# Output projection and top-2 routing: two stages, or one pipeline over blocks of 512 tokens

## Chip, cores and metric

The kernel runs on one core of a Trainium2 chip. The metric is the device time of one execution in microseconds (us), taken as the median of several runs. TensorE is called PE here, VectorE DVE, ScalarE ACT, GpSimd POOL and SyncE SP; SP issues all the transfers (DMAs) of this kernel.

## The reference, cut to what matters

The input is 16 sequences of 256 tokens with 256 features. A mixer (a gated recurrence with 32 heads) is followed by a mixture of 8 low-rank experts, each behind a layer norm. The part that matters here lies between them:

```
Y = Y * silu(gate)                       # gate = layernorm(x) @ W_gate.T, 512 wide
x = x + Y @ W_out.T                      # 512 -> 256
h = layernorm(x)                         # the second norm
gate_logits = h @ gate_w.T               # 8 experts
topw, sel = top_k(gate_logits, 2)
topw = softmax(topw, axis=1)             # axis 1 is the 256 tokens of a sequence
x = x + experts(h, topw, sel)
```

The softmax goes over the tokens of one sequence, so a sequence's two rows of weights need the logits of all its 256 tokens, and of nothing else.

## The kernel before, in words

Tokens are laid out as 32 tiles of 128 (`TILES`), four to a block of 512 (`BLK`, `TPB`), so there are 8 blocks (`NBLK`), each holding two sequences. A matmul that must keep fp32 precision is done in three passes over high and low halves in fp32r (`three_passes`, L73 to L75), so everything that feeds a matmul is split: ACT copies the high half, DVE or POOL subtracts it to get the low half. Every engine runs its own instruction stream in order; semaphores are the only order between them.

After the mixer two stages follow each other, with a barrier of all engines between them.

`stage_mixer_out` goes over the blocks. PE projects the gate (four groups of 128 channels, six matmuls of 512 columns each, into the four banks `ps_g`), ACT takes Silu of each into `sg` (L924), POOL multiplies it into `yb`, which SP has loaded with eight DMAs a block (L872, L944), ACT and DVE split the product into `u_h` and `u_l` (L929, L957), and PE projects it one block later (48 matmuls of 256 columns, L73 to L75 into `ps_o`). DVE adds the residual into `x`, which stays whole in SBUF, and takes `bn_stats` of each tile (L964, L970); SP stores the block to `x1`. After the last block `finish_moments` turns the statistics of all 32 tiles into mean and 1/std with seven short DVE instructions, one Sqrt on ACT (L933) and a reciprocal.

`stage_route` then loads the routing and the expert weights (`weights.load`, POOL having zeroed the buffers first), and goes over the blocks again: DVE normalises (`rt_xn`, L1140), PE transposes (L1069), ACT and DVE split the result into `x2h` and `x2l` (L1117, L1152; two buffers each), SP stores both (L1041, L1044), PE computes the transposed logits into `ps_l`, ACT copies them to `lgT` (L1122), PE transposes them back, DVE copies them to `lg` (L1156). The expert weights are split by ACT (L811) and POOL (L816) between the blocks, into the SBUF of `xh` and `xl`, which nobody reads any more. When all 32 tiles are there, DVE picks the two best experts (13 instructions on 32 tiles, L1165 to L1187), PE transposes the two best logits and the one-hot masks, DVE and ACT do the softmax of all 16 sequences at once, and SP stores `hot` and `soft`. `stage_experts` reads `x2h`, `x2l`, `hot` and `soft` back from DRAM.

Of the kernel before, what the change touches and what calls it, by code (L numbers as in the profile page):

```python
# [18 lines left out]
P = 128  # L19
# [799 lines left out]
def stage_mixer_out(nc, d, keep):  # L819

    with ExitStack() as ctx:
        sc = Scope(nc, ctx, "out")
        x_sb, mean, rstd, xh, xl = (keep[n] for n in ("x", "mean", "rstd", "xh", "xl"))
        wg_h, wg_l = keep["wg_h"], keep["wg_l"]
        wo_h, wo_l = (sc.sb(n, [P, CT, DM], F32R) for n in ("wo_h", "wo_l"))
        every = (slice(None), slice(None), slice(None))
        weights = Weights(sc, "w", [("out", wo_h, wo_l, [(every, d["w_out"])])])  # L830
        st = sc.sb("st", [P, TILES, 6])
        yb = [sc.sb(f"yb{k}", [P, CT, BLK]) for k in range(2)]
        sg = [sc.sb(f"sg{ct}", [P, BLK]) for ct in range(CT)]
        u_h = [sc.sb(f"u_h{k}", [P, CT, BLK], F32R) for k in range(2)]
        u_l = [sc.sb(f"u_l{k}", [P, CT, BLK], F32R) for k in range(2)]
        ps_g = [sc.bank(f"ps_g{ct}") for ct in range(CT)]
        ps_o = [sc.bank(f"ps_o{b}") for b in range(2)]
        y_in = [sc.sem(f"y_in{k}") for k in range(2)]
        x_in = [sc.sem(f"x_in{k}") for k in range(2)]
        g_done, sg_done, u_done, uh_done, ul_done = (  # L840
            sc.sem(n) for n in ("g_done", "sg_done", "u_done", "uh_done", "ul_done"))
        o_done, x_done, stats_done, step, var_ready, root_done, rstd_done, x_out = (
            sc.sem(n) for n in ("o_done", "x_done", "stats_done", "step", "var_ready", "root_done",
                                "rstd_done", "x_out"))
        block = ctx.enter_context(nc.Block())

        def slots(eng, slot):
            for n in range(2):
                slot(n, n % 2)
            with eng.Fori(1, NBLK // 2) as q:  # L850
                for k in range(2):
                    slot(q * 2 + k, k)
            for n in range(NBLK, NBLK + 2):
                slot(n, n % 2)

        def live(n):
            return not isinstance(n, int) or 0 <= n < NBLK

        @block.sync
        def _(sp):  # L860
            weights.load(sp)
# [3 lines left out]
            def slot(n, k):  # L865
                if live(n):

                    at_least(sp, ul_done, CT * (n - 1))
                    for half in range(2):
                        rows = slice(half * GCH, (half + 1) * GCH)  # L870
                        for ct in range(CT):
                            sp.dma_start(yb[k][rows, ct, :].rearrange("p (s l) -> p s l", l=SEQ),  # L872
                                         y_view[half, :, ct, bass.ds(n * 2, 2), :]).then_inc(y_in[k], 16)
                    sp.dma_start(x_sb[:, bass.ds(n * TPB, TPB), :], x_view[:, bass.ds(n * TPB, TPB), :]
                                 ).then_inc(x_in[k], 16)
                if live(n - 2):

                    sp.wait_ge(x_done, 2 * (n - 1))
                    sp.dma_start(d["x1"][:, bass.ds((n - 2) * TPB, TPB), :],
                                 x_sb[:, bass.ds((n - 2) * TPB, TPB), :]).then_inc(x_out, 16)  # L880
# [95 lines left out]
def stage_route(nc, d, keep, expert_weights):  # L976
# [3 lines left out]
    with ExitStack() as ctx:  # L980
# [739 lines left out]
```

## Time and profile before

| | us |
|---|---|
| median of 3 runs (lowest, highest) | 2055.07 (2054.79, 2062.38) |
| the profiled execution, its own time | 2063.75 |
| its span in the profile | 2062.0 |
| PE busy over the span | 1905.9 (92%) |
| DVE busy | 1521.6 (74%) |
| POOL busy | 1228.2 (60%) |
| ACT busy | 1083.5 (53%) |

The span is cut into 40 slices on the page. The mixer fills the first 28, the two stages that the change touches lie in slices 29 to 32, and the experts fill the rest. In the page's row for the granted TensorE clock the slices of the mixer and of the experts stand at 9 (tenths of full speed), and only the slices around the two stages are lower (7). A group of instructions on one engine has a busy time, a mean, and the idle time ahead of it with what ended it.

### The profile page before, as it was taken

The page shows a single profiled execution, that of the slowest core. Times are in us where ns is not written, and L with a number is a line of the kernel's source. Part 1 is how long each engine was busy: PE and PEld are TensorE (multiplying, and loading weights), DVE is VectorE, ACT ScalarE, POOL GpSimd, SP SyncE. Part 2 cuts the span into 40 slices and gives each one's busy share as a digit, 9 for nine tenths or more (in the row PEclk, how much of TensorE's full clock was granted, in tenths as well). Part 3 has the DMA queues.
Part 4 walks back from the last instruction along what each step waited for, and adds up shares of the span by engine and source line. Part 5 has one row for each costly group of instructions (what it writes and reads, how often), then busy time and mean ns, then how long its engine had stood idle before and what let it go on. Part 6 is the DMA issues. An engine that isn't in the chain of part 4 may idle for free. (4 is left out here: it accounts for less than half of the span.)

```text
span 2062.0 us, 33808 instructions
## 1 busy us (share of the span) xinstructions
PE 1905.9 (92%) x11718; PEld 1682.1 (82%) x11718; DVE 1521.6 (74%) x2468; ACT 1083.5 (53%) x1881; POOL 1228.2 (60%) x1730
## 2 busy tenths in 40 slices
PE   3773999999999999999999999999896599999997
PEld 3772888888888888888888888888795488888886
DVE  5995778778778778778778778777456387777775
ACT  3664556566566656656556556565433243333332
POOL 2553666666666666666666666665444176666664
PEclk9886999999999999999999999999997799999998
DMA  3335334333334233333343443440656411111210
GB/s 105 122 133 159 94 73 95 87 75 85 85 78 81 86 81 74 89 85 74 88 85 73 90 85 71 71 85 14 166 158 234 126 38 60 58 59 57 60 38 21
DMA packets 138565, 180.34 MB, mean 87 GB/s; under 512 B 43665, under 2 KB 83889, under 8 KB 138417
## 3 DMA queue, kind: packets, MB, share of 16 engines
q1 hardware_dynamic: 138416, 178.44, 35.0%
q8 instruction: 84, 1.38, 0.3%
q14 instruction: 65, 0.52, 0.1%
HBM read 135.64 MB, written 42.76 MB: 87 GB/s over the span
## 5 line engine op out<-in xcount | busy, mean ns | idle before, releaser
L604 POOL TENSOR_SCALAR mix_dec<-mix_cum,c_cumT 128x256 f32<-128x256 f32 (+1 forms) x1024 | 417.3, 428 | 397.3 <-DVE mix_ps_c L770 388.9
L644 PE MATMUL mix_ps_c<-mix_bc 128*128 128x128 f32 (+1 forms) x3072 | 547.9, 271 | 1.5 <-DVE mix_m_l L779 1.1
L762 DVE TENSOR_TENSOR mix_bc<-mix_ps_p,mix_bc 128x512 fp32r<-128x512 f32 x512 | 346.8, 687 | 191.3 <-ACT mix_bc L725 124.0
L644 PEld LDWEIGHTS mix_ps_c<-mix_bc 128*128 128x128 f32 x3072 | 459.6, 190 | 19.0 <-issue 3.2
L732 ACT ACTIVATE mix_m_h<-mix_ps_c 128x384 fp32r<-128x384 f32 x512 | 249.5, 492 | 412.2 <-DVE mix_ps_c L770 411.9
L73 PE MATMUL mix_ps_p<-m_xh,mix_w_h 128*128 128x512 f32 x1024 | 400.7, 391 | 14.6 <-DVE mix_w_l L739 10.7
L74 PE MATMUL mix_ps_p<-m_xl,mix_w_h 128*128 128x512 f32 x1024 | 400.8, 391 | 0.0
L75 PE MATMUL mix_ps_p<-m_xh,mix_w_l 128*128 128x512 f32 x1024 | 400.4, 391 | 0.0
L610 POOL TENSOR_TENSOR mix_dec<-mix_dec,mix_mask 128x512 f32<-128x512 f32 x256 | 332.2, 1298 | 21.3
L770 DVE TENSOR_TENSOR mix_ps_c<-mix_ps_c,mix_dec 128x384 f32<-128x384 f32 x512 | 283.9, 560 | 66.6 <-PE mix_ps_c L644 66.0
L779 DVE TENSOR_TENSOR mix_m_l<-mix_ps_c,mix_m_h 128x384 fp32r<-128x384 f32 x512 | 274.1, 549 | 22.4 <-ACT mix_m_h L732 4.7
L657 PE MATMUL mix_ps_y<-mix_m_h,mix_vp 128*128 128x256 f32 (+1 forms) x1024 | 283.7, 277 | 1.0 <-DVE mix_m_l L779 1.0
L654 PE MATMUL mix_ps_y<-mix_m_l,mix_vp 128*64 128x256 f32 (+1 forms) x1024 | 259.1, 253 | 0.0
L1548 POOL TENSOR_TENSOR ffn_ch_f<-ffn_ch_f,ffn_wbc 128x512 f32<-128x512 f32 (+1 forms) x96 | 160.0, 1670 | 136.9 <-DVE ffn_ch_f L1617 130.3
L73 PEld LDWEIGHTS mix_ps_p<-m_xh,mix_w_h 128*128 128x128 f32 x1024 | 193.2, 189 | 47.1 <-issue 11.3
L75 PEld LDWEIGHTS mix_ps_p<-m_xh,mix_w_l 128*128 128x128 f32 x1024 | 192.8, 188 | 41.2
L74 PEld LDWEIGHTS mix_ps_p<-m_xl,mix_w_h 128*128 128x128 f32 x1024 | 193.0, 188 | 31.3
L723 ACT ACTIVATE mix_dec<-mix_dec 128x768 f32<-128x768 f32 x256 | 214.4, 838 | 5.2 <-POOL mix_dec L610 5.2
L657 PEld LDWEIGHTS mix_ps_y<-mix_m_h,mix_vp 128*128 128x128 f32 x1024 | 192.4, 188 | 11.5 <-DVE mix_m_l L779 1.2
L721 ACT ACTIVATE mix_bc<-mix_ps_p 128x512 fp32r<-128x512 f32 x256 | 153.6, 600 | 82.8 <-PE mix_ps_p L75 79.1
L725 ACT ACTIVATE mix_bc<-mix_ps_p 128x512 fp32r<-128x512 f32 x256 | 153.2, 598 | 0.1
L654 PEld LDWEIGHTS mix_ps_y<-mix_m_l,mix_vp 128*64 128x64 f32 x1024 | 139.9, 137 | 0.0
(239 smaller groups left out, 3251.4 us busy)
## 6 DMA issues: line engine op xcount, KB each, us to landing
mix_cum<-cum_scratch SPq DMA_DIRECT2D x64, 1024.0 KB, 9.2
vT_scratch<-e_vs SPq DMA_DIRECT2D x16, 512.0 KB, 3.0
val_scratch<-e_vtok SPq DMA_DIRECT2D x16, 512.0 KB, 2.7
mix_w_raw<-w_bc SPq DMA_DIRECT2D x32, 256.0 KB, 4.4
mix_vst<-val_scratch SPq DMA_DIRECT2D x128, 64.0 KB, 6.9
mix_vT<-vT_scratch SPq DMA_DIRECT2D x64, 128.0 KB, 2.9
y_scratch<-mix_yst SPq DMA_DIRECT2D x64, 128.0 KB, 2.5
out_yb<-y_scratch SPq DMA_DIRECT2D x64, 128.0 KB, 2.9
```

Source lines behind the costliest of these rows:

```text
L73: pe.matmul(out, wh, xh, start=start, stop=False, skip_group_check=skip)
L74: pe.matmul(out, wh, xl, start=False, stop=False, skip_group_check=skip)
L75: return pe.matmul(out, wl, xh, start=False, stop=stop, skip_group_check=skip)
L604: last = pool.tensor_scalar(dec[t % 3][:, s, c * SEQ:c * SEQ + w], cum[i % 3][:, j, s * SEQ + c * P:(s + 1) * SEQ], ncumT[:, tile, g * GH ...
L610: pool.tensor_tensor(tri, tri, mask[:].unsqueeze(1).unsqueeze(1).broadcast_to([P, 2, 2, P]), ALU.add).then_inc(msk_done, 1)
L644: return pe.matmul(ps_c[:, s, c * SEQ:c * SEQ + SEQ - c * P], bc[t % 2][:, keys, 0, own], bc[t % 2][:, queries, 1, seen], start=c == 1 and ...
L654: return pe.matmul(ps_y[0:GCH, seen], vp[o][:, s * CPS + c, j, 0, :], m_l[t % 2][:, s, mine], start=False, stop=(j == GH - 1 and s == 1 an ...
L657: return pe.matmul(ps_y[:, seen], vp[o][:, s * CPS + c, j, :, :].rearrange("p h q -> p (h q)"), m_h[t % 2][:, s, mine], start=(j == 0 and ...
L732: act.activation(m_h[(t - 1) % 2][:, s, :], ps_c[:, s, 0:LW], ACT.Copy).then_inc(mh_done, 1)
L762: v.tensor_tensor(bc[t % 2][:, 1, b, :], ps_p[(2 * t + b) % PB][:], f32(bc[t % 2][:, 0, b, :]), ALU.subtract).then_inc(bl_done, 1)
L770: v.tensor_tensor(ps_c[:, s, 0:LW], ps_c[:, s, 0:LW], dec[(t - 1) % 3][:, s, :], ALU.mult).then_inc(mt_done, 1)
L779: v.tensor_tensor(m_l[(t - 1) % 2][:, s, :], ps_c[:, s, 0:LW], f32(m_h[(t - 1) % 2][:, s, :]), ALU.subtract).then_inc(ml_done, 1)
```

## The change

The two stages become one, `stage_back`, with no barrier in it. All loops are written out, and slot s works on block s for the gate, on block s-1 for the output projection and the residual, on block s-2 for the norm and its transpose, and on block s-3 for the logits. The order within a slot, on each engine:

- PE: gate(s), logits(s-3), output projection(s-1), transpose of the logits(s-3), transpose of the normalised block(s-2)
- ACT: four Silu(s), Sqrt(s-2), copy of the logits(s-3), four `u_h`(s), two `x2h`(s-2)
- DVE: two `x2l`(s-3), two `u_l`(s), normalise(s-2), two `u_l`(s), residual, statistics and moments(s-1), `lg`(s-3)
- SP: eight loads of `yb`(s+1), store of `x1`(s-2), load of `x`(s), stores of `x2h` and `x2l`(s-3)

`x` is held per block in two buffers, the moments are made per block (the same seven short instructions, on 4 tiles instead of 32), `ps_g` and `sg` have two buffers instead of four, and `xn`, `x2h`, `x2l` and `lgT` one instead of two. The expert weights are loaded in slot 2 and split in slots 7 to 9 (ACT) and after the last multiplication (POOL). The two best experts and the softmax come in three parts, of blocks 0 to 3, 4 to 5 and 6 to 7: `route(0)` in slot 7, `route(1)` in slot 10, `route(2)` at the end.

The core of the diff:

```diff
-            keep["x"] = sc.sb("x1", [P, TILES, DM])
-            stage_mixer_out(nc, d, keep)
             w, items = expert_weights(keep["xh"], keep["xl"], d)
-            stage_route(nc, d, keep, items)
+            stage_back(nc, d, keep, items)
...
+        PARTS = ((0, 4), (4, 6), (6, 8))
...
+            def load_x(n):
+                k = n % 2
+                at_least(sp, xn_ready, n - 1)
+                at_least(sp, x1_out[k], 16 * (n // 2))
+                sp.dma_start(x_sb[k][:], x_view[:, n * TPB:(n + 1) * TPB, :]).then_inc(x_in[k], 16)
...
+            for s in range(LASTSTEP + 1):
+                if live(s + 1):
+                    load_y(s + 1)
+                if s == 0:
+                    load_x(1)
+                if s == 2:
+                    expert_w.load(sp)
+                if live(s - 2):
+                    m = s - 2
+                    sp.wait_ge(x_done, 2 * (m + 1))
+                    sp.dma_start(d["x1"][:, m * TPB:(m + 1) * TPB, :], x_sb[m % 2][:]).then_inc(x1_out[m % 2], 16)
+                    if live(s):
+                        load_x(s)
+                if live(s - 3):
+                    m = s - 3
+                    sp.wait_ge(hi_done, m + 1)
+                    sp.dma_start(d["x2h"][m], f32(x2h[:])).then_inc(x2_out, 16)
+                    sp.wait_ge(lo_done, m + 1)
+                    sp.dma_start(d["x2l"][m], f32(x2l[:])).then_inc(x2_out, 16)
```

On PE:

```diff
+            for s in range(LASTSTEP):
+                if live(s):
+                    gate(s)
+                if live(s - 3):
+                    logits(s - 3)
+                if s == NBLK:
+                    turn_part(0)
+                if live(s - 1):
+                    project_out(s - 1)
+                if live(s - 3):
+                    turn_logits(s - 3)
+                if live(s - 2):
+                    turn(s - 2)
```

On ACT:

```diff
+            for s in range(LASTSTEP):
+                if live(s):
                     for ct in range(CT):
+                        act.wait_ge(g_done, CT * s + ct + 1)
+                        at_least(act, u_done, CT * s + ct - 1)
+                        act.activation(sg[ct % 2][:], ps_g[ct % 2][:], ACT.Silu).then_inc(sg_done, 1)
+                if live(s - 2):
+                    act.wait_ge(var_ready, s - 1)
+                    act.activation(rstd[s % 2][:], rstd[s % 2][:], ACT.Sqrt).then_inc(root_done, 1)
+                if live(s - 3):
+                    act.wait_ge(l_done, s - 2)
+                    at_least(act, lt_done, s - 3)
+                    act.activation(lgT[:], ps_l[:], ACT.Copy).then_inc(lT_done, 1)
+                if live(s):
+                    at_least(act, o_done, 2 * (s - 1))
                     for ct in range(CT):
+                        act.wait_ge(u_done, CT * s + ct + 1)
+                        act.activation(u_h[s % 2][:, ct, :], yb[s % 2][:, ct, :], ACT.Copy).then_inc(uh_done, 1)
+                if live(s - 2):
+                    m = s - 2
+                    act.wait_ge(tr_done, m + 1)
+                    at_least(act, l_done, m)
+                    at_least(act, x2_out, 32 * m)
+                    for kt in range(KT):
+                        last = act.activation(x2h[:, kt, :], ps_t[kt][:], ACT.Copy)
+                    last.then_inc(hi_done, 1)
```

## Rows read from the trace of the kernel before

**Rows 1.** The page: its first line, and the granted TensorE clock in 40 slices.

```profile
span 2062.0 us, 33808 instructions
...
PEclk9886999999999999999999999999997799999998
```

**Rows 2.** Table of stretches: both stages, steady blocks, routing blocks, tail; columns in first row.

```profile
core 0: us, PE busy (x) PEld busy (x) DVE busy (x) ACT busy (x) POOL busy (x), PEclk, DMA share, GB/s
...
1452.40:1614.80 162.40, 127.82 (x726) 112.20 (x726) 88.94 (x162) 62.92 (x106) 69.36 (x53) 0.86 0.59 184
...
1470.70:1549.90 79.20, 79.06 (x528) 73.14 (x528) 43.12 (x72) 31.93 (x56) 36.70 (x28) 1.00 0.55 166
...
1560.20:1602.70 42.50, 32.31 (x144) 26.87 (x144) 26.55 (x52) 21.17 (x34) 19.71 (x12) 0.73 0.72 270
...
1602.70:1614.80 12.10, 1.50 (x6) 0.83 (x6) 5.89 (x18) 1.43 (x4) 0.00 (x0) 0.66 0.09 24
```

**Rows 3.** Timeline of PE: start us, duration us, engine, line, operation, tiles, count, idle before.

```profile
1476.59 0.40 PE L73 MATMUL out_ps_g<-m_xh,k_wg_h 128*128 x1
...
1482.05 0.28 PE L73 MATMUL out_ps_o<-out_wo_h,out_u_h 128*128 128x256 f32 x1
...
1576.78 0.80 PE L73 MATMUL rt_ps_l<-rt_x2h,rt_wr_h 128*128 128x512 f32 x1 [4.74 <-DVE rt_x2l L1152]
...
1577.37 0.63 PE L74 MATMUL rt_ps_l<-rt_x2l,rt_wr_h 128*128 128x512 f32 x1
...
1584.21 1.04 PE L1069 MATMUL rt_ps_t<-rt_ident,rt_xn 128*128 128x128 f32 x8
```

**Rows 4.** Timeline of ACT, both stages.

```profile
1458.79 1.06 ACT L811 ACTIVATE out_wo_h<-out_w_out 128x1024 fp32r<-128x1024 f32 x1 [11.50 <-DMA out_w_out<-w_out]
...
1459.87 1.28 ACT L924 ACT_TABLE_LOAD   x1
...
1461.16 2.07 ACT L924 ACTIVATE out_sg<-out_ps_g 128x512 f32<-128x512 f32 x4
...
1505.27 2.18 ACT L929 ACTIVATE out_u_h<-out_yb 128x512 fp32r<-128x512 f32 x4
...
1541.05 1.28 ACT L933 ACT_TABLE_LOAD   x1
...
1562.25 1.09 ACT L1117 ACTIVATE rt_x2h<-rt_ps_t 128x512 fp32r<-128x512 f32 x2 [4.67 <-PE rt_ps_t L1069]
```

**Rows 5.** Timeline of DVE, both stages.

```profile
1505.92 3.18 DVE L957 TENSOR_TENSOR out_u_l<-out_yb,out_u_h 128x512 fp32r<-128x512 f32 x4 [4.58 <-ACT out_u_h L929]
...
1563.37 1.29 DVE L1152 TENSOR_TENSOR rt_x2l<-rt_ps_t,rt_x2h 128x512 fp32r<-128x512 f32 x2 [0.34 <-ACT rt_x2h L1117]
...
1564.57 1.37 DVE L1140 TENSOR_SCALAR rt_xn<-k_x,k_mean,k_rstd 128x256 f32<-128x256 f32 x4
...
1587.71 6.00 DVE L1140 TENSOR_SCALAR rt_xn<-k_x,k_mean,k_rstd 128x256 f32<-128x256 f32 x4
...
1602.75 0.42 DVE L1165 TENSOR_REDUCE rt_best<-rt_lg 128x32 f32<-128x256 f32 x1
```

**Rows 6.** Timeline of SP's DMA issues.

```profile
1500.82 6.13 SPq L872 DMA_DIRECT2D out_yb<-y_scratch  x8
...
1555.78 0.59 SPq L806 DMA_DIRECT2D rt_w_au<-up_a  x1
...
1565.24 0.58 SPq L806 DMA_DIRECT2D rt_w_db<-down_b  x1
...
1609.75 2.73 SPq L1050 DMA_DIRECT2D hot_scratch<-rt_hotT  x4
...
1614.80 0.35 SPq L1345 DMA_DIRECT2D ffn_x2h<-x2h_scratch  x1
```

**Rows 7.** DMA issues, 1452 to 1640 us: KB each, median us from issue to landing.

```profile
k_x<-x SPq DMA_DIRECT2D x8, 512.0 KB, 4.0
...
x2l_scratch<-rt_x2l SPq DMA_DIRECT2D x8, 512.0 KB, 2.8
```

More of the change, by code:

```diff
@@ L845, in stage_mixer_out @@
-        block = ctx.enter_context(nc.Block())
[L847 to L854, printed above, removed]
+        x_sb = [sc.sb(f"x{k}", [P, TPB, DM]) for k in range(2)]
+        st = [sc.sb(f"st{k}", [P, TPB, 6]) for k in range(2)]
+        mean, rstd = ([sc.sb(f"{n}{k}", [P, TPB]) for k in range(2)] for n in ("mean", "rstd"))
@@ L856, in live @@
         def live(n):
-            return not isinstance(n, int) or 0 <= n < NBLK
+            return 0 <= n < NBLK
         @block.sync
         def _(sp):
-            weights.load(sp)
             y_view = d["y"].rearrange("(c f s) r l -> f r c s l", c=CT, f=2)
             x_view = d["x"].rearrange("s (c p) d -> p (s c) d", p=P)
[L865 to L880, printed above, removed]
@@ L881, in _, with load_y @@
-            slots(sp, slot)
-            sp.wait_ge(x_out, 16 * NBLK)
+            def load_y(n):
+                k = n % 2
+                at_least(sp, ul_done, CT * (n - 1))
+                for half in range(2):
+                    rows = slice(half * GCH, (half + 1) * GCH)
+                    for ct in range(CT):
+                        sp.dma_start(yb[k][rows, ct, :].rearrange("p (s l) -> p s l", l=SEQ),
+                                     y_view[half, :, ct, n * 2:n * 2 + 2, :]).then_inc(y_in[k], 16)
@@ L912, in _, with gate @@
-            slots(pe, slot)
+            def gate(n):
+                cols = slice(n * BLK, (n + 1) * BLK)
+                for ct in range(CT):
+                    at_least(pe, sg_done, CT * n + ct - 1)
+                    for kt in range(KT):
+                        last = three_passes(pe, ps_g[ct % 2][:], wg_h[:, kt, ct * P:(ct + 1) * P],
+                                            wg_l[:, kt, ct * P:(ct + 1) * P], xh[:, kt, cols], xl[:, kt, cols],
+                                            kt == 0, kt == KT - 1)
+                    last.then_inc(g_done, 1)
@@ new lines, in _, with low, normalise @@
+            out_w.split_lo(v)
+            route_w.split_lo(v)
+            def low(s, ct):
+                v.wait_ge(uh_done, CT * s + ct + 1)
+                v.tensor_tensor(u_l[s % 2][:, ct, :], yb[s % 2][:, ct, :], f32(u_h[s % 2][:, ct, :]), ALU.subtract
+                                ).then_inc(ul_done, 1)
+            def normalise(m):
+                k = m % 2
+                v.wait_ge(root_done, m + 1)
+                v.reciprocal(rstd[k][:], rstd[k][:]).then_inc(rstd_done, 1)
+                v.wait_ge(rstd_done, m + 1)
+                at_least(v, tr_done, m)
+                for q in range(TPB):
+                    last = v.tensor_scalar(xn[:, q, :], x_sb[k][:, q, :], mean[k][:, q:q + 1], rstd[k][:, q:q + 1],
+                                           ALU.subtract, ALU.mult)
+                last.then_inc(xn_ready, 1)
@@ L1201 @@
+            highest(1)
+            share(1)
+            route(2)
+            highest(2)
+            share(2)
 EXPERT_WEIGHTS = (("au", [KT, P]), ("ag", [KT, P]), ("wu", [KT, HP]), ("wg", [KT, FULL * P]), ("bu", [HP]), ("bg", [HP]),
```

519 lines of the change are left out of this document (239 added, 280 removed).

## The prediction

> **What bounds the kernel now.** I read the page first: the granted TensorE clock stands near its full 2.4 GHz over the mixer and the experts and is lower only around the two stages that are touched [rows 1]. The table of stretches then prices these: from the mixer's barrier (1452.4) to SP's first load for the experts (1614.80, in rows 6) they take 162.4 us, of which PE is busy 127.8 [rows 2]. What follows that load is the same code, so the change is worth whatever it does to these 162.4 us. They are: a start of 18; 79.2 us in which the gate and the output projection run with no gap at full clock, so PE is the bound; some 10 of norm, barrier and first loads; 42.5 us of routing blocks at a clock of 0.73, where PE waits for the other engines; and a tail of 12.1 in which almost nothing is busy [rows 2].
>
> In the timeline of PE the 24 matmuls of one gate take 5.46 (1476.59 to 1482.05), 1.37 a group of six [rows 3]. The 79.2 us hold six gates and eight projections, so a projection costs (79.2 - 6 x 5.46) / 8 = 5.8. Logits are six such matmuls, 1.37; eight transposes 1.04, four half of that [rows 3].
>
> **What the change can save, and why PE won't bound it.** A full slot has 5.46 + 1.37 + 5.8 + 0.52 + 1.04 = 14.2 us of PE, eight slots' worth 114. With nothing in the way the 10 us between the stages and the gaps of the routing blocks would go. But the slot closes two loops through in-order queues.
>
> *The tables.* Silu and Sqrt now alternate, so each slot has two table loads. One takes 1.28 us, and the next ACT instruction starts 0.01 later [rows 4]. The load comes right behind the instruction before it, not behind the wait of its own (at 1541.05, long before the Sqrt) [rows 4]. The load for Sqrt lies beside PE's work. The one for Silu stands behind `x2h`, which needs the transpose, PE's last work of the slot: `x2h` 1.09, load 1.28, Silu 0.52 [rows 4] make about 3.3 with latencies, where PE has 2.73 of work before it needs one of the two `ps_g` banks back. So PE stalls 0.6, and a slot is 14.8. The Trainium skill's page "ScalarE: Activation LUTs" ("What ACT_TABLE_LOAD costs") adds a drain of about 1.38 us to each load, 2.66 in all; by it two loads would add 2.8 to a slot. No gap of that kind stands between the load and the Silu here.
>
> *The stores.* This is the step I take as deciding. SP runs `load_x(s)` ahead of the stores of `x2h` and `x2l`(s-3), and `load_x(s)` waits for `xn_ready` of block s-2, which comes late in slot s. ACT's `x2h`(s-2) waits until both stores have landed, since there is one buffer. Behind that wait on ACT stand the table load and the Silus of the next slot, and behind them the gate on PE. I call "mark" the moment at which PE starts the third gate group of a slot, the first that needs a Silu of the same slot. From mark to mark:
> - two gate groups 2.7, last Silu 0.6, with latencies 3.5
> - table load 1.28, Sqrt of four columns (no such row; between 0 and 0.5 I take 0.2): 5.0
> - copy of the logits and the first `u_h`, 0.55 each: 6.1
> - two `u_l` 1.4 (3.18 for four [rows 5], one of those beside POOL), reciprocal 0.2, four normalisations 1.37 [rows 5]: 9.1
> - SP: load of `x`, then the two stores. The bounds are 0.8 of issuing plus a lone store's 2.8, and a load's 4.0 plus twice a store's own 2.8 [rows 7]: 3.6 to 9.6. The routing blocks moved 270 GB/s at a DMA share of 0.72, so 375 at full share [rows 2], or 1.4 us for 512 KB. 4.0 + 2 x 1.4 is 6.8, but the row's 4.0 has the load queued behind `yb` loads; I take 6.0: 15.1
> - `x2h`, table load, Silu: 18.1
>
> That is over 14.8, so PE waits some 4 us a slot, and the clock comes in: after an idle time of 4.74 the matmuls took 0.63 instead of 0.39, a pace of 0.43 instead of 0.23 [rows 3], the level of 1.2 GHz. Twelve matmuls of the loop at that pace are 2.4 more, none at all is 0; I take 1.8. A slot becomes **19.9**. The DVE work (`x2l` 1.29, `u_l` 3.2, normalise 1.6, residual and moments about 3.9) is 10, POOL's 5.4: neither binds. The seven short moment instructions, now 56 instead of 7, lie in the idle time of DVE while ACT goes through its four Silus.
>
> **The walk,** in us from the stage's start (1452.4).
> - *Start.* `w_out` is now issued behind eight `yb` loads (6.13 [rows 6]) and POOL's zeroing of the expert buffers is moved here, beside those loads. Before, ACT got `w_out` at 6.4 and finished the first Silu at about 9.4 [rows 4]; `w_out` lands some 4 later, so the first mark is at 13.4. Slot 1's is at 21.3 (the chain of `u` through the two `sg` buffers), slot 2's at 32.5 (a gate and a projection), slot 3's at 45.2 (a projection and a transpose more, and the first Silu load).
> - *Slot 3.* SP can start `yb`(3) when `u_l` of block 1 is done (28.1), 6.1, and then issues 15 expert loads, 10.0 us from first to last [rows 6]: 44.2. Nobody waits for these weights, but `load_x` also waits for the `x1` store of its buffer to land, which is issued just before it and queued behind them: 47.6. Then 6.5 for `load_x(2)` and `yb`(4), another `x1` store's landing of some 4, and only at 58.1 `load_x(3)` and the first stores of `x2`. They land at 64.1, so the next mark is at 67.2, 22.0 after the last.
> - *Slots 4 to 7.* Three times 19.9: the mark of slot 7 is at 126.9.
> - *Drain.* From that mark: `x2`(4) has landed at 17.4, `x2h`(5) is done at 18.5, four weight splits on ACT go ahead of the Sqrt for block 6 (about 3.4). `route(0)` on DVE, 13 instructions between 0.2 and 0.42 [rows 5], about 3.8, delays the residual(6) and with it `x2l`(5): 21.7. Logits(5) at low clock 24.3, projection(7) 32.0, transpose(6) 33.3, `x2h`(6) 34.6, table load and Exp of part 0 36.5, `share(0)` ahead of `x2l`(6) on DVE 38.4, logits(6) 41.0, transpose(7) 44.3, `x2h`(7) 45.6, `x2l`(7) 46.9, logits(7) 49, back in `lg` 50.7. The normalisations of blocks 6 and 7 lie beside POOL's splitting, where four took 6.00 instead of 1.37 [rows 5]. Then part 1's softmax 52.7, `route(2)` 3.0, transposes, Exp, shares 57.4, three stores 1.6 (0.68 each for `hot` [rows 6]), landing and barrier 2.3: 61.3. Before, the tail from the last logits on was 12.1 [rows 2]; now 10.6, since parts 1 and 2 follow each other.
>
> Sum: 126.9 + 61.3 = 188.2 against 162.4, **25.8 us slower**. The saved barrier and the 10 us between the stages are in it. On the profiled execution's 2063.75 (span 2062.0 and 1.75 around it) that is 2089.6. This execution lies 8.7 above the median of 2055.07, and the difference is the same wherever an execution lies, so I predict 2055.07 + 25.8 = 2080.9.
>
> **Rivals.**
> - *PE bound, not slower.* If `x2`(s-3) lands before the transpose(s-2) ends, a slot is 14.8. The mark of slot 7 comes at 45.2 + 4 x 14.8 = 104.4 and the drain is 2.4 shorter: 163.3, so 0.9 slower, 2056; with the drain at full clock and no contention with POOL, up to 8 less, 2048. It decides once the x load and the stores together land within 6.0 - (18.1 - 14.8) = 2.7 us. The one store of 2.8 [rows 7] speaks against it. Chance 0.18, of which 0.07 is under 2044.8.
> - *Short landing.* Stores overlap the load of `x` and land in 3.6, the clock holds: a slot is 15.7, slot 3 2.4 shorter, drain 2.4 shorter: 45.2 + 19.6 + 47.1 + 58.9 = 170.8, 8.4 slower, 2063.5. Chance 0.13, range 2058 to 2069.
> - *Longer loop.* Landing in 9.6 with `yb` and `x1` in the queue, or each of the loop's two table loads followed by a pause as long as itself (2 x 1.28), and the low clock all through: a slot is 23 to 24, slot 3 and the drain 3 longer each: 194 + 10 = 204, 42 slower, 2097. The Trainium skill's drain, above, would be such a pause; the traces show none so far. Chance 0.16.
> - *Forecast,* 2068 to 2092: 0.53.
>
> The range that holds 8 of 10 goes from 2054 to 2100. A difference under 0.5% (10.3 us) can't be told from none. Faster: 0.08 (the first rival's share and 0.01 for what I have missed). Same: 0.21 (rest of the first, most of the second). Slower: 0.71.
>
> **What would show it.** In the changed profile: ACT's `x2h` idle for some 4 us ahead of it with the store of `x2l` as releaser, from slot 3 to 7; PE idle ahead of the gate's third group, released by Silu; starts of the gates about 20 us apart (14.8 says the first rival, 16 the second, 23 the third); clock of about 0.8 there. Fifteen table loads in the stage, each 1.28. The first Silu at about 13 from the stage's start; SP's first expert load at about 188. Wrong would be: gates 15 us apart, or a drain under 50.

## The result, and the profile after

The changed kernel takes 2097.4 us in the median (2092.3 to 2099.5, four runs), the kernel before 2055.6 in the same session; the ratio is 1.019, 95% interval 1.016 to 1.022, so it is slower by some 40 us. The profiled execution took 2098.28, 34.5 more than the one of before (2063.75). The page's two lines that answer to [rows 1]:

```profile
span 2096.5 us, 33503 instructions
...
PEclk9885999999999999999999999998978699999998
```

The table of stretches of the kernel after, from the first instruction of the new stage to SP's first load for the experts, then slot 3 to slot 4, slots 4 to 7 and the drain (columns in its first row):

```profile
core 0: us, PE busy (x) PEld busy (x) DVE busy (x) ACT busy (x) POOL busy (x), PEclk, DMA share, GB/s
1452.20:1651.50 199.30, 134.44 (x730) 113.55 (x730) 100.03 (x253) 79.44 (x131) 66.53 (x52) 0.82 0.50 150
...
1498.70:1526.10 27.40, 14.47 (x92) 12.49 (x90) 11.91 (x35) 8.69 (x14) 5.06 (x4) 0.87 0.84 228
1526.10:1590.20 64.10, 48.70 (x270) 42.17 (x270) 26.25 (x76) 26.73 (x45) 15.26 (x12) 0.87 0.48 143
1590.20:1651.50 61.30, 35.15 (x182) 28.26 (x182) 39.27 (x106) 24.19 (x42) 22.49 (x13) 0.72 0.26 100
```

The one stage takes 199.3 us where the two took 162.4 [rows 2], 36.9 more. What follows SP's first load (at 1651.48) takes 445.0, and took 447.2 before, so nothing was lost there. PE was busy for 134.4 us in place of 127.8, for nearly the same number of matmuls (730 and 726) at a lower granted clock (0.82 against 0.86). So some 30 of the 36.9 us are time in which PE stands idle. Where they lie is told by the start of the first Silu of each slot on ACT:

```profile
1461.74 1.06 ACT L811 ACTIVATE bk_wo_h<-bk_wo_out 128x1024 fp32r<-128x1024 f32 x1 [14.64 <-DMA bk_wo_out<-w_out]
1465.02 0.42 ACT L811 ACTIVATE bk_wr_h<-bk_wr_route 128x256 fp32r<-128x256 f32 x1 [2.23 <-DMA bk_wr_route<-w_route]
...
1466.75 1.09 ACT L1048 ACTIVATE bk_sg<-bk_ps_g 128x512 f32<-128x512 f32 x2
...
1526.12 1.09 ACT L1048 ACTIVATE bk_sg<-bk_ps_g 128x512 f32<-128x512 f32 x2
...
1545.47 1.09 ACT L1067 ACTIVATE bk_x2h<-bk_ps_t 128x512 fp32r<-128x512 f32 x2 [8.50 <-DMA x2l_scratch<-bk_x2l]
1546.58 1.28 ACT L1048 ACT_TABLE_LOAD   x1
1547.87 1.09 ACT L1048 ACTIVATE bk_sg<-bk_ps_g 128x512 f32<-128x512 f32 x2
```

The first line shows `w_out` at 9.5 us from the stage's start (1452.2), the second the copy of `w_route`, whose wait of 2.23 stands ahead of the first Silu. Then the pair of lines of the steady slots: from one slot's first Silu (1526.12) to the next (1547.87) are 21.75 us, and 8.50 of them ACT stands ahead of `x2h` for the store of `x2l`. The table load of 1.28 and the Silu follow with 0.01 between. The next two such distances, called pitches from here on, are 20.9 and 20.8. All waits of that line, in the view of one source line:

```profile
L1067 ACT ACTIVATE bk_x2h<-bk_ps_t x16: 591/597/598, 1496.3 to 1633.4; 128x512 fp32r<-128x512 f32 x16
...
  DMA x2l_scratch<-bk_x2l: 50.4, 5
  PE bk_ps_t L976: 12.6, 3
```

50.4 us in the five slots 3 to 7 go to that one store; the longest, 16.65, is in slot 3. PE's timeline in slot 4 shows the same stall at its end, and what it does to the clock:

```profile
1526.77 0.80 PE L73 MATMUL bk_ps_g<-m_xh,k_wg_h 128*128 128x512 f32 x1 [13.28 <-ACT bk_sg L1048]
...
1528.21 0.63 PE L73 MATMUL bk_ps_g<-m_xh,k_wg_h 128*128 128x512 f32 x1
```

The third gate group waits 13.28 us for the Silu, and the matmuls behind it take 0.63 instead of 0.40, the level of 1.2 GHz, as in [rows 3]: the granted clock is 0.50 from 1526.8 to 1530.0. And SP's queue shows why the store is late, the same order in every slot:

```profile
1499.11 0.92 SPq L926 DMA_DIRECT2D x_scratch<-bk_x  x1
1505.78 0.38 SPq L893 DMA_DIRECT2D bk_x<-x  x1
1506.20 5.16 SPq L886 DMA_DIRECT2D bk_yb<-y_scratch  x8
...
1516.23 0.38 SPq L893 DMA_DIRECT2D bk_x<-x  x1
...
1538.28 0.40 SPq L893 DMA_DIRECT2D bk_x<-x  x1
1538.72 0.51 SPq L932 DMA_DIRECT2D x2h_scratch<-bk_x2h  x1
1539.27 0.43 SPq L934 DMA_DIRECT2D x2l_scratch<-bk_x2l  x1
```

In slot 4 (the last three lines) the load of `x` goes out at 1538.28, when block 2 has been normalised, and the two stores, whose data had been there since slot 3, behind it; ACT has its buffer back at 1545.47. In slot 3 (the lines above) the store of `x1` stands behind the expert loads and takes 6.7 us until the load of `x` that waits for it may go; the next load of `x` and the first stores of `x2` go out only at 1516.23.

### The profile page after: what moved, and what is told of

The parts are those of the page before. It is cut to its first block and busy times, and to the rows that moved or that the text cites. A ratio compares the mean times of both kernels' runs of the same rounds, so it can differ in the third digit from the quotient of the medians.

```text
span 2096.5 us, 33503 instructions
## 1 busy us (share of the span) xinstructions
PE 1912.3 (91%) x11722; PEld 1683.7 (80%) x11722; DVE 1532.6 (73%) x2559; ACT 1099.8 (52%) x1906; POOL 1225.7 (58%) x1729
## 3 DMA queue, kind: packets, MB, share of 16 engines
q1 hardware_dynamic: 138432, 178.44, 34.6%
## 5 line engine op out<-in xcount | busy, mean ns | idle before, releaser
L73 PE MATMUL mix_ps_p<-m_xh,mix_w_h 128*128 128x512 f32 x1024 | 401.3, 392 | 13.3 <-DVE mix_w_l L739 9.9
L610 POOL TENSOR_TENSOR mix_dec<-mix_dec,mix_mask 128x512 f32<-128x512 f32 x256 | 332.4, 1298 | 21.4
L657 PEld LDWEIGHTS mix_ps_y<-mix_m_h,mix_vp 128*128 128x128 f32 x1024 | 192.4, 188 | 11.5 <-DVE mix_m_l L779 1.2
```

The source lines that it names most:

```text
L73: pe.matmul(out, wh, xh, start=start, stop=False, skip_group_check=skip)
L610: pool.tensor_tensor(tri, tri, mask[:].unsqueeze(1).unsqueeze(1).broadcast_to([P, 2, 2, P]), ALU.add).then_inc(msk_done, 1)
L657: return pe.matmul(ps_y[:, seen], vp[o][:, s * CPS + c, j, :, :].rearrange("p h q -> p (h q)"), m_h[t % 2][:, s, mine], start=(j == 0 and ...
```

## Experiments

The theory after reading this trace: most of the loss is SP's order (the stores of `x2` behind the load of `x`, in slot 3 also behind the expert loads and the `x1` store), and the rest is a drain of 61 us in which nothing overlaps well. The rivals: the chain of tables, Silus and splits is long by itself, and the drain is what its chain makes it whatever the order.

One table for all runs. The pitches are those between the first Silus of slots 3 to 4, 4 to 5, 5 to 6 and 6 to 7; "to slot 7" is from the stage's start to the end of slot 7's first Silu (the mark of the prediction, within 0.1); the drain runs from there to SP's first load for the experts. All from the profiled execution; the ratio is that of the timed runs against the kernel before, run beside them, with its interval.

| kernel | pitches | to slot 7 | drain | stage | median | ratio |
|---|---|---|---|---|---|---|
| before | | | | 162.4 | 2055.6 to 2059.4 | 1 |
| changed | 27.4, 21.8, 20.9, 20.8 | 138.0 | 61.3 | 199.3 | 2097.4 | 1.019 (1.016, 1.022) |
| e1_swap | 21.7, 16.9, 14.5, 14.5 | 116.2 | 64.1 | 180.3 | 2077.1 | 1.008 (1.006, 1.010) |
| e2_two | 14.5, 25.7, 14.5, 15.1 | 118.6 | 63.6 | 182.2 | 2078.6 | 1.009 (1.007, 1.012) |
| e3_order | 25.2, 18.6, 16.9, 17.9 | 125.1 | 65.9 | 191.0 | 2089.6 | 1.015 (1.012, 1.017) |
| e4_copy | 26.8, 19.7, 20.3, 18.5 | 132.1 | 61.4 | 193.5 | 2091.7 | 1.015 (1.013, 1.018) |
| e5_late | 19.3, 21.1, 25.2, 21.4 | 134.4 | 61.4 | 195.9 | 2093.7 | 1.017 (1.015, 1.020) |
| e6_nosplit | 22.0, 16.7, 14.6, 14.6 | 114.4 | 58.2 | 172.7 | 2070.3 | 1.006 (1.004, 1.008) |
| e7_one | 21.1, 16.8, 14.5, 14.5 | 114.1 | 55.1 | 169.2 | 2067.4 | 1.004 (1.003, 1.006) |
| e12_peorder | 21.3, 16.7, 14.5, 14.5 | 113.0 | 54.6 | 167.6 | 2067.4 | 1.006 (1.004, 1.007) |
| e11_queue | 16.7, 15.9, 14.5, 14.5 | 108.4 | 63.6 | 171.9 | 2067.2 | 1.005 (1.004, 1.007) |
| e9_bestsqrt | 14.5, 15.7, 17.3, 17.2 | 110.6 | 47.6 | 158.2 | 2055.6 | 0.998 (0.997, 0.999) |
| e10_best | 15.8, 14.5, 14.5, 14.5 | 106.8 | 46.0 | 152.8 | 2049.9 | 0.997 (0.996, 0.998) |
| e13_pool | 14.8, 14.5, 14.6, 14.5 | 106.8 | 54.0 | 160.8 | 2058.0 | 1.000 (0.999, 1.002) |

The kernel before scatters between 2052 and 2063 over the sessions. Where medians and stages disagree by a few us, the stage of one execution and a median of several are being compared. How far single executions scatter can be read from e1, e6, e7 and e12: until late in slot 7 they run nearly the same code, and "to slot 7" is 113.0 to 116.2. So differences of some 3 us in a stage or a median are not leaned on. In the diffs below some lines are words in place of code.

**e1: the two stores ahead of the load.**

```diff
+ stores of x2h and x2l (s-3)
  store of x1 (s-2), load_x(s)
- stores of x2h and x2l (s-3)
```

> In each slot SP issues the stores of x2h and x2l (block s-3) ahead of the x1 store and of the load of x that waits for xn_ready. Nothing else differs from the changed kernel, and no wait is taken away. My theory (the stores of x2 are late because they stand behind load_x, and ACT's x2h waits for them): the idle time of ACT ahead of x2h released by the x2l store (50.4 us in five slots) falls under 12, all of it in slot 3; marks (start of the third gate group) 15 us apart from slot 4 on instead of 21; the stage (start to SP's first expert load) 199 less 27, about 172; the kernel 27 us faster than the changed one, still some 10 slower than the one before. Rival (the chain of engines through Sqrt, logits, u and the norm sets the slot, and the store's wait only fills idle time of ACT): less than 5 us.

Measured: the stage is 19.0 shorter, the median 20.3. From slot 5 on the pitch is 14.5, ACT waits once (10.9 us, slot 3) for a store, and PE is the bound, with the 14.8 that the prediction worked out for that case 0.3 too much. ACT's timeline, slots 3 and 5:

```profile
1517.32 1.08 ACT L1067 ACTIVATE bk_x2h<-bk_ps_t 128x512 fp32r<-128x512 f32 x2 [10.91 <-DMA x2l_scratch<-bk_x2l]
...
1548.73 1.09 ACT L1067 ACTIVATE bk_x2h<-bk_ps_t 128x512 fp32r<-128x512 f32 x2 [3.73 <-PE bk_ps_t L976]
```

The theory holds and its size is off (19 to 20 where it gave 27): slot 3 and slot 4 stay long, and the drain gives 2.8 back. With the expert loads spread as well (e11) the pitch of slot 3 is 16.7 in place of 21.7.

**e2: two buffers for `x2h`,** one for `x2l`, so that it is DVE that waits for the store.

```diff
- at_least(act, x2_out, 32 * m)
+ at_least(act, x2h_out[m % 2], 16 * (m // 2))
...
+ at_least(v, x2l_out, 16 * (s - 3))
```

> The changed kernel with two buffers for x2h instead of one (x2l keeps one, and DVE waits for its store, at the start of the next slot). SP's order stays as it is. My theory: ACT doesn't wait for stores any more in any slot, slots of about 15 us from slot 3 on, PE bound with a stall of 0.6 for the table load; 32 us less in slots 3 to 6 and 2 in the drain, so the stage takes 165 and the kernel is 34 us faster than the changed one, within 5 of the one before. Rival (chain of engines): less than 5 us. If DVE's new wait is late instead, PE would wait ahead of the logits, released by DVE.

Measured: half of what was expected, 17.1 in the stage. Slot 3 is at once at 14.5, which no other edit but e9's spread loads reached, but slot 4 is 25.7. DVE's timeline shows where it went:

```profile
1523.08 1.29 DVE L1193 TENSOR_TENSOR bk_x2l<-bk_ps_t,bk_x2h 128x512 fp32r<-128x512 f32 x2 [9.74 <-DMA x2l_scratch<-bk_x2l]
```

The wait moved from ACT to DVE, where the normalisation and with it the load of `x` stand behind it. A buffer more on one of two tensors moves the stall by a slot.

**e3: SP still waits for the normalisation ahead of the stores,** but issues them ahead of the load. It separates the two parts of the order: being late, and sharing the transfer with the load.

```diff
  wait for x1's data; store of x1 (s-2)
  wait for xn_ready (s-2) and for x1's landing
+ stores of x2h and x2l (s-3)
  load of x (s)
- stores of x2h and x2l (s-3)
```

> SP still waits for xn_ready of block s-2 at the same place, but issues the two stores of x2 first and the load of x behind them. It tells the wait from the transfer in front: now x2l lands 7.2 us after load_x's issue. My theory: it lands 3.4 after xn_ready, so a slot is 3.8 shorter, four slots and the drain 17 to 19 us in all. If only the wait counted (transfers side by side), 0 to 4. If the order counted alone, as much as with the stores ahead of the wait, 27.

Measured: 8.3 in the stage, 7.8 in the median, half of what was expected. ACT's waits for the store fall to 5.8 to 6.1 a slot from 8.1 to 8.7, so the load's own transfer cost the stores some 2.5 us, and what stands ahead of the stores in time is the larger part: e1, in which they wait neither for the normalisation nor for the store of `x1`, gains 10.7 more.

**e4: Copy in place of Sqrt,** which leaves the square root of the second norm out, and with it the alternation of tables (2 table loads in the stage instead of 15).

```diff
- act.activation(rstd[s % 2][:], rstd[s % 2][:], ACT.Sqrt)
+ act.activation(rstd[s % 2][:], rstd[s % 2][:], ACT.Copy)
```

> The Sqrt of each block's variance is a Copy here (the square root is left out), so ACT keeps Silu's table: 4 table loads in the stage instead of 15 or so. SP's order and the buffers as in the changed kernel. My theory: both loads of a slot lie in the loop from mark to mark, 2 x 1.28, so four slots are 2.6 shorter each, the drain 1 to 3: 11 to 13 us. A load with a hidden pause of its own length: 20 or more. Rival (the store's wait swallows the time ahead of it): only the load behind x2h counts, 5 to 6.

Measured: 5.8 in the stage for thirteen table loads, half of the 11 to 13 of the theory and what the rival gave them. That is 0.6 to 2.3 a slot; in slot 3 `x2h` starts at the same time as with them (1523.75), because it waits for the store either way. Most loads lie in time that the store takes anyway.

**e5: the expert loads in slot 4** instead of slot 2.

```diff
- if s == 2:
-     expert_w.load(sp)
...
+ if s == 4:
+     expert_w.load(sp)
```

> The changed kernel with SP's loads of the expert weights moved from slot 2 to slot 4, nothing else. Theory (in slot 3 the store of x1 and the load of x stand on SP behind the nine expert loads, and the store of x2 behind those): the stretch from slot 3's to slot 4's first Silu falls from 27.4 to about 21 to 22, the pitch that the later slots have, and the stall comes back in part in slot 4, whose x stores stand ahead of the loads here but whose successors share the DMA with them: total about 3 to 6 us under the changed kernel. Rival (slot 3 is long for the low clock and the Silus, not for the queue): slot 3 stays at 26 to 28 and the total within 1 us.

Measured: the pitch from slot 3 falls from 27.4 to 19.3, and that from slot 5 rises from 20.9 to 25.2, behind the moved loads: 3.4 in the stage. In one piece they hold up the queue's neighbours wherever they stand.

**e6: GpSimd's subtraction left out.** The low halves of the expert weights are then not made.

```diff
- expert_w.split_lo(pool)
```

> e1_swap with GpSimd's making of the low halves of the expert weights left out (they are then not computed, so the router of the expert stage multiplies by stale halves; that part of the computation is missing). Theory (the drain of 64 us holds about 10 us in which VectorE's small operations of the moments and of the second part's routing run slowly beside GpSimd): the drain falls from 64 to about 54 and the total by 8 to 11 us against e1_swap. Rival (those slow operations lie beside TensorE's and the transfers' time, or TensorE's order of logits(5) ahead of project_out(7) sets the drain): under 4 us.

Measured: the drain falls from 64.1 to 58.2, the median by 6.8 (by the ratios 4.7), where 10 and 8 to 11 were expected. The mechanism is there, smaller than expected. What it looks like in e1, on DVE and on POOL over the same time:

```profile
1581.48 1.39 DVE L1124 BATCH_NORM_STATS2 bk_st<-bk_x 128x6 f32<-128x256 f32 x4
1582.91 1.49 DVE L1126 TENSOR_TENSOR bk_mean<-bk_st 128x4 f32<-128x4 f32 x1
...
1584.50 2.74 DVE L1129 TENSOR_SCALAR bk_mean<-bk_mean 128x4 f32<-128x4 f32 x1
1587.15 0.15 DVE L1130 SCALAR_TENSOR_TENSOR bk_rstd<-bk_rstd 128x4 f32<-128x4 f32 x1
```

```profile
1580.94 3.43 POOL L816 TENSOR_TENSOR m_xl<-bk_we_wu,m_xh 128x1536 fp32r<-128x1536 f32 x1
1584.34 2.88 POOL L816 TENSOR_TENSOR m_xl<-bk_we_wg,m_xh 128x1280 fp32r<-128x1280 f32 x1
```

Operations on four numbers a partition, 0.17 us otherwise, take 1.49 and 2.74, and each ends when POOL's subtraction does (1580.94 + 3.43 = 1584.37, 1584.34 + 2.88 = 1587.22).

**e7: one part of routing instead of three.**

```diff
- PARTS = ((0, 4), (4, 6), (6, 8))
+ PARTS = ((0, 8),)
```

> e1_swap with the two best experts and the softmax taken in one part over all eight blocks behind the last block instead of three parts. If the parts hide routing behind the blocks, one part at the end is 4 to 8 us longer, since the longer comparisons and the softmax then all lie behind the last logits. If the parts' operations only stand in the way of the last blocks' moments on VectorE (route(1) with 3.35 and 1.18 us operations beside GpSimd), one part is within 3 us of e1_swap or faster. I expect within 3 us.

Measured: 9.7 less in the median (8 by the ratios), the drain 55.1 instead of 64.1. Three parts cost more than they hid; I had given that at most 3. PE's timeline shows where, in e1 and then in e7:

```profile
1576.73 1.04 PE L976 MATMUL bk_ps_t<-bk_ident,bk_xn 128*128 128x128 f32 x8
1589.12 0.80 PE L73 MATMUL bk_ps_l<-bk_x2h,bk_wr_h 128*128 128x512 f32 x1 [11.36 <-DVE bk_x2l L1188]
```

```profile
1582.34 0.79 PE L73 MATMUL bk_ps_l<-bk_x2h,bk_wr_h 128*128 128x512 f32 x1 [4.69 <-DVE bk_x2l L1183]
```

In e1 the 13 operations of `route(0)` (3.8 us) stand on DVE ahead of the residual, its moments and `x2l`(5), so the moments fall beside POOL's subtractions; PE waits 11.36 us for `x2l`, and in e7 4.69. The one long part at the end takes 7.2 us (1608.78 to 1615.94 in DVE's timeline: 13 operations, the maximum and the sharing) where the second and third part of e1 took 13.7 (1614.06 to 1627.78), of which some 4 are operations made longer beside POOL.

**e12: `project_out`(7) ahead of the logits(5) on PE,** and the transposes of `x` ahead of those of the logits, on e1.

```diff
+ if s == NBLK:
+     project_out(s - 1)
+     turn_part(0)
  logits(s - 3)
- if s == NBLK:
-     turn_part(0)
- project_out(s - 1)
...
  turn(s - 2)
+ if s >= NBLK:
+     turn_logits(s - 3)
```

> e1_swap with TensorE's order changed in the last slots: project_out(7) ahead of logits(5), and the transposes of x ahead of those of the logits. Theory (in e1_swap TensorE stood 11.4 us before logits(5) with project_out(7), whose inputs were there, queued behind it): the drain falls by 3 to 7 us. Rival (VectorE's chain of route(0), residual, moments and xn beside GpSimd is what is late, and TensorE's order only moves the idle time): within 2 us of e1_swap.

Measured: the drain 54.6, 9.5 less where 3 to 7 were expected, the median 9.7 less (5 by the ratios). In e1 the projection stood for those 11.36 us behind the logits although its inputs were there. Its order and the parts overlap in what they cure: e12 and e7 each take 9 to 9.5 from the drain, and e13 below, which has both, has a drain of 54.0, hardly less than either.

**e11: the changed kernel with SP's order alone mended:** `w_out` ahead of `yb`, the stores first, and the expert loads spread over slots 1, 2, 3, 4 and 6.

```diff
+ if s in (1, 2, 3, 4, 6):
+     expert_w.load(sp, *{1: (0, 3), 2: (3, 5), 3: (5, 6), 4: (6, 7), 6: (7, 9)}[s])
```

> The changed kernel with SP's queue alone put otherwise: w_out ahead of y, the stores of x2 ahead of the store of x1 and the load of x, the expert loads spread over slots 1, 2, 3, 4 and 6; engines, parts and orders as changed. Theory: the whole loss of the slots goes (mark of slot 7 at about 102 from the start against 138), the drain of 61 to 64 stays: a stage of 164 to 168, 2060 to 2066 in all, no longer slower than the kernel before by a measurable amount or by at most 0.4%. Rival (part of the slots' length is not the queue's): over 2070.

Measured: 108.4 to slot 7 instead of 138.0, so 29.6 us of the loss were in SP's queue; the drain stays (63.6). In all 2067.2, 1 us beyond what was expected, with a mark 6 and a stage 4 us later than expected, and still 0.5% slower than before. The queue explains the loss but not why there is no gain: with it mended, the stage is still 9.5 longer than the two stages were. ACT's first lines show that `w_out` did not set the start:

```profile
1456.43 1.06 ACT L811 ACTIVATE bk_wo_h<-bk_wo_out 128x1024 fp32r<-128x1024 f32 x1 [9.70 <-DMA bk_wo_out<-w_out]
1464.07 0.42 ACT L811 ACTIVATE bk_wr_h<-bk_wr_route 128x256 fp32r<-128x256 f32 x1 [6.58 <-DMA bk_wr_route<-w_route]
```

`w_out` is there 5 us earlier than in the changed kernel, but ACT then waits 6.58 us for `w_route`, and the first Silu comes at 13.9 us from the start instead of 14.5.

**e9: a version that should beat both.** SP's order as in e11 with the expert loads in slots 3 to 5, e12's order on PE, `route(0)` earlier and two parts instead of three, the first softmax ahead of `x2h` on ACT, and the low halves of the expert weights made on DVE in the last slots.

```diff
- PARTS = ((0, 4), (4, 6), (6, 8))
+ PARTS = ((0, 4), (4, 8))
...
+ if s in (3, 4, 5):
+     expert_w.load(sp, *((0, 4), (4, 7), (7, 9))[s - 3])
...
- expert_w.split_lo(pool)
+ if s == NBLK + 1:
+     expert_w.split_lo(v, 0, 4)
+ if s == NBLK + 2:
+     expert_w.split_lo(v, 4, None)
```

> The pipeline of the changed kernel with its queues in another order: w_out loaded first; the stores of x2 ahead of the store of x1 and the load of x on SP; the expert loads spread over slots 3, 4 and 5; in the last slots project_out ahead of the logits on TensorE; the first part's routing a slot position earlier and two parts in place of three; the low halves of the expert weights made on VectorE in the gaps of the last two slots instead of on GpSimd. Theory: slots of 14.5 us bounded by TensorE from slot 1 on (about 43 to slot 3's mark, 4 x 14.5 behind it) and a drain of 44 to 50: a stage of 147 to 155 against 162.4 in the kernel before, so 2042 to 2052 in all. Rival (the drain is a chain through the four engines that neither order nor GpSimd shortens): drain 60 or more, total 2058 or more.

Measured: 2055.6, 0.17% faster than before (interval 0.06 to 0.29%), short of the 2042 to 2052 that I wrote: the drain came as expected (47.6), the slots did not. SP's timeline shows what the expert loads did:

```profile
1515.96 0.78 SPq L930 DMA_DIRECT2D x_scratch<-bk_x  x1
1524.69 0.39 SPq L893 DMA_DIRECT2D bk_x<-x  x1
...
1533.57 0.59 SPq L924 DMA_DIRECT2D x2h_scratch<-bk_x2h  x1
1534.21 0.43 SPq L926 DMA_DIRECT2D x2l_scratch<-bk_x2l  x1
```

The store of `x1` needs 8.7 us to land behind them, eight `yb` loads and the two stores of `x2` (1515.96 to 1524.69), and in slot 5 the stores of `x2` start at 1533.57 and release ACT at 1540.85.

**e10: e9 with three things more:** loads spread as in e11, one part of routing, and the splitting of the expert weights put where ACT and DVE sat idle.

```diff
- PARTS = ((0, 4), (4, 8))
+ PARTS = ((0, 8),)
...
+ if s == NBLK - 1:
+     expert_w.split_hi(act, 0, 4)    # ahead of x2h
...
+ if s == NBLK:
+     expert_w.split_hi(act, 4, 7)    # behind the Sqrt
```

> The version of e9 with three things more: one part of routing behind the last block, SP's expert loads spread over slots 1, 2, 3, 4 and 6, and the splitting of the expert weights put where ScalarE and VectorE sat idle in e9's last slots. Theory: slots 4 and 5, 17.3 and 17.2 us in e9 behind a late store of x2l, go to 14.5 (6 to 7 us gone), and the drain gains 2 to 4 from a ScalarE without the first softmax in its way: a stage of 147 to 151 against 158.2 in e9, 2044 to 2050 in all, faster than the kernel before by 0.4 to 0.7%. Rival (the loads take from the stores' transfers wherever they stand, and the longer routing eats the gain of the drain): 2053 to 2057.

Measured: 2049.9, 0.32% faster than before (interval 0.20 to 0.44%), at the upper end of what was expected, and a stage of 152.8, 2 us over it. Of the 5.4 us that the stage is shorter than in e9, 3.8 lie before slot 7 ends and 1.6 in the drain; the three edits were not run one by one. ACT's timeline shows steady slots:

```profile
1508.27 1.09 ACT L1074 ACTIVATE bk_x2h<-bk_ps_t 128x512 fp32r<-128x512 f32 x2 [5.00 <-DMA x2l_scratch<-bk_x2l]
...
1510.67 1.09 ACT L1049 ACTIVATE bk_sg<-bk_ps_g 128x512 f32<-128x512 f32 x2
...
1522.81 1.08 ACT L1074 ACTIVATE bk_x2h<-bk_ps_t 128x512 fp32r<-128x512 f32 x2 [3.73 <-PE bk_ps_t L976]
...
1525.21 1.09 ACT L1049 ACTIVATE bk_sg<-bk_ps_g 128x512 f32<-128x512 f32 x2
...
1537.34 1.09 ACT L1074 ACTIVATE bk_x2h<-bk_ps_t 128x512 fp32r<-128x512 f32 x2 [3.72 <-PE bk_ps_t L976]
```

From 1510.67 to 1525.21 are 14.54 us, and what `x2h` waits for is PE's transpose and no longer a store. The first line is the one wait for a store that is left.

**e13: e10 with GpSimd making the low halves again.** All of the computation is there; only the engine of nine subtractions differs.

```diff
+ expert_w.split_lo(pool)
...
- expert_w.split_lo(v, 0, 2)
- expert_w.split_lo(v, 2, 4)
- expert_w.split_lo(v, 4, None)
```

> e10_best with the low halves of the expert weights made by GpSimd again, as in the changed kernel, instead of VectorE; all of the computation is there. Theory (VectorE's short operations and normalisations are slowed while GpSimd subtracts): xn of blocks 6 and 7 and the moments in the last slots lengthen as they did in e7_one (5.6 and 3.2 us for four normalisations against 1.4), the drain grows from 46 to 51 to 54, and the total by 4 to 8 us over e10_best. Rival (the two engines don't disturb each other enough to reach the end, and VectorE is relieved of 8.6 us of splitting): within 1.5 us of e10_best or faster.

Measured: 8.2 us more in the median (6.8 by the ratios), the drain 54.0 instead of 46.0, and the way to slot 7 the same to 0.1 (106.8). DVE's timeline in e10, then in e13, and POOL's in e13:

```profile
1562.58 1.38 DVE L1108 TENSOR_SCALAR bk_xn<-bk_x,bk_mean,bk_rstd 128x256 f32<-128x256 f32 x4
1563.88 1.28 DVE L1098 TENSOR_TENSOR bk_u_l<-bk_yb,bk_u_h 128x512 fp32r<-128x512 f32 x2
...
1570.11 1.38 DVE L1108 TENSOR_SCALAR bk_xn<-bk_x,bk_mean,bk_rstd 128x256 f32<-128x256 f32 x4
```

```profile
1566.31 2.24 DVE L1109 TENSOR_SCALAR bk_xn<-bk_x,bk_mean,bk_rstd 128x256 f32<-128x256 f32 x4
1568.47 4.52 DVE L1099 TENSOR_TENSOR bk_u_l<-bk_yb,bk_u_h 128x512 fp32r<-128x512 f32 x2
1572.92 1.28 DVE L1119 TENSOR_TENSOR bk_x<-bk_ps_o,bk_x 128x512 f32<-128x512 f32 x2
1574.12 1.39 DVE L1122 BATCH_NORM_STATS2 bk_st<-bk_x 128x6 f32<-128x256 f32 x4
...
1578.04 5.63 DVE L1109 TENSOR_SCALAR bk_xn<-bk_x,bk_mean,bk_rstd 128x256 f32<-128x256 f32 x4
```

```profile
1568.49 3.95 POOL L816 TENSOR_TENSOR m_xl<-bk_we_wu,m_xh 128x1536 fp32r<-128x1536 f32 x1
1572.41 3.37 POOL L816 TENSOR_TENSOR m_xl<-bk_we_wg,m_xh 128x1280 fp32r<-128x1280 f32 x1
```

The same instructions: four `xn` take 1.38 alone and 2.24 and 5.63 beside POOL, two `u_l` 1.28 alone and 4.52. The residual (1.28) and the statistics (1.39) run beside POOL's subtraction of 1572.41 to 1575.78 at their own speed. The Trainium skill's page "SBUF — State Buffer" ("Who interferes with whom") says that the two engines take a shared pair of ports in turn, each for a whole instruction, when VectorE has two inputs in SBUF or runs in a two-port mode, and that an instruction with one SBUF input outside these modes does not contend. The traces agree where they can tell: `u_l` has both inputs in SBUF and waits, the residual has one in PSUM and does not, and in e1 the small operations end with POOL's. `xn` has one large input and is slowed all the same; whether it runs in a two-port mode no run here shows.

e13 says one thing more. It has the whole pipeline, its queue, orders and parts mended, and only GpSimd's subtractions as they were, and it takes what the kernel before takes (ratio 1.000, 0.999 to 1.002). So merging the stages won nothing by itself that can be measured, and the 0.32% of e10 goes with the move of the subtractions to VectorE. The kernel before has them on GpSimd too, beside its normalisations (6.00 instead of 1.37 [rows 5]); what moving them there alone would give was not tried.

## Why the prediction was right, and where it was off

The direction and the mechanism came as forecast, the size did not: the median difference is 41.9 where I gave 25.8, and the time, 2097.4, lies at the upper end of the range (2054 to 2100), above the band of 2068 to 2092 to which I gave the largest chance. The mechanism is more than argued: e1, which only moves the stores, takes 19.0 us from the stage, and e11, which changes nothing but SP's queue, 27.4. By the profiles the stage grew by 36.9; the kernel before scatters by several us (against its medians in the other sessions, 2056.6 to 2059.4, the difference is 38 to 41). The 11.1 us between 25.8 and 36.9 all lie before the drain, in three terms.

- **Start to slot 3, 47.1 against 45.2.** The first Silu came at 14.5 where I had about 13. I let `w_out` bound it, and it landed at 9.5, but the split of `w_route` stands between it and the first Silu on ACT and waited 2.2 us more, a term that the sum didn't have. e11 shows that `w_route` is the bound: with `w_out` there 5 us earlier the first Silu is only 0.6 earlier, less than the scatter of this start (13.5 to 15.5 over the kernels that don't touch it).
- **Slot 3 to slot 4, 27.4 against 22.0.** The step "queued behind them: 47.6" was mis-sized. SP came to the store of `x1` at 46.9 (forecast 44.2), and it landed 6.7 later (1499.11 to 1505.78) where I had 3.4, behind the expert loads; the stretch's DMA share is 0.84. What follows took 10.5, as forecast, so `load_x(3)` went at 64.0 instead of 58.1, and ACT had its buffer 7.5 later instead of 6.0. e5 shows that 8 us go when the expert loads go (27.4 to 19.3), and e1 that the excess over the steady pitch stays when only the stores are moved (21.7 over 14.5, where it was 27.4 over 20.8).
- **Slots 4 to 7, 63.5 against 59.7.** From mark to the normalisation 11.5, forecast 9.1 plus 1.8 for the clock; from the load of `x` until ACT has its buffer 7.2, forecast 6.0 out of bounds of 3.6 to 9.6; `x2h`, table load and Silu 3.0, as forecast. The landing is the term that was most mis-sized. The stores of `x2h` and `x2l` have a median landing of 5.1 and 5.5 here, where the lone store took 2.8 [rows 7]; in the list of DMA issues, 1452 to 1652 us:

```profile
x2l_scratch<-bk_x2l SPq DMA_DIRECT2D x8, 512.0 KB, 5.5
```

I had reckoned the two stores at a full share of 375 GB/s; over the 7.2 us from 1538.3 to 1545.5 the table of stretches gives 258 GB/s at a share of 0.73. The `yb` loads that SP issues behind the stores in slots 4 and 5 are not the reason, since in slots 6 and 7, where none follows, the same stretch took 7.1 and 7.4.
- **Drain, 61.3 against 61.3.** Its steps agree to about 2 us each: `x2h`(5) done at 19.2 (18.5), logits(5) 23.5 (24.3), `x2h`(6) 32.4 (34.6), logits(6) 39.1 (41.0), logits(7) 48.1 (49). The last stretch, from logits(7) on, took 13.2 where I had 12.3. So the agreement to 0.1 is in part luck, errors of up to 2 us that made up for each other, but no large ones. What I missed is that this drain was not a fixed cost: three edits on e1, e6, e7 and e12, each take 6 to 9.5 us from its 64.1.

**The rivals.** PE bound: it would have been so had the stores not been behind the load; e1 shows the pitch, 14.5. Short landing: refuted, 7.2. The longer loop, 2097: its total is the closest of all, by way of parts of it only. Landing was 7.2 and not 9.6, the pitch 20.8 to 21.8 and not 23 to 24, and no pause follows a table load: of fifteen loads, each of 1.28, fourteen have the next instruction 0.01 later (the last waits for its input), so the drain that the Trainium skill's page "ScalarE: Activation LUTs" ("What ACT_TABLE_LOAD costs") adds doesn't show in this trace. e4 puts the price of thirteen such loads at 5.8 us in this stage.

**The signs.** `x2h` idle with the store of `x2l` as releaser in slots 3 to 7: seen, though 8.1 to 8.7 us and 16.65 rather than "some 4". Four was what I expected PE to stall, and PE's stalls there are 13.3 and then 5.0, 4.7 and 5.1. Gates about 20 apart: 20.8 to 21.8. Clock about 0.8: 0.87 in slots 4 to 7. Neither sign of being wrong, gates 15 us apart or a drain under 50, was there.

## To carry to other kernels

When two loops are merged into one pipeline, write down each in-order queue and look at what stands behind each wait: here one DMA load that waits for a late result, ahead of two stores whose data was ready, cost 20 of 40 us, and swapping them needs no buffer (e1). Spread large loads that nobody needs soon over the slots, in pieces that fit beside each slot's own transfers, since in one piece they push every store behind them (e5, e9, e10). And where GpSimd subtracts SBUF operands while VectorE has a chain on the critical path, price VectorE at GpSimd's duration: e13 against e10 is 7 to 8 us for nine instructions on the other engine. That move is also all that was won here: the pipeline with GpSimd's subtractions left in place (e13) is as fast as the two stages, so ask of a merged pipeline what its last slots cost before counting the barrier that it saves.

## What the runs showed of the hardware

- VectorE operations of 0.17 us on 128 x 4 elements took up to 2.74 (e1) and one of 0.22 on 128 x 64 took 3.35 (in the changed kernel and e1), beside a subtraction on GpSimd. I had allowed for the normalisations there, by [rows 5], but not for the short ones.
- 512 KB stores of SP's queue that follow a load and each other landed after 5.1 and 5.5 us in the median, and the store of `x1` behind the expert loads after 6.7, about twice the 2.8 of the lone one. The mean DMA share over slots 4 to 7 is only 0.48, but it is 0.73 in the 7.2 us in which load and stores are under way (slot 4), so the mean over a slot hides the crowding.
- A buffer more, a wait moved: with two `x2h` buffers the pitch of slot 3 fell from 27.4 to 14.5 and that of slot 4 rose to 25.7. The best of these stages (152.8) is 9.6 us shorter than the two stages of before, and the whole kernel 6.7; the 46 us from slot 7 to the hand-over are still a chain through four engines. Whether these could be shortened further wasn't tried.
